# Attention and FFN block on eight cores: which queue issues the late loads, and in what order the images of the last pairs are written

**Profile.** One profiled execution on the slowest core, in us unless ns is written; L12 is line 12 of the kernel. 1 busy time (PEld: TensorE's weight loads), 2 busy tenths in 40 slices (PEclk: granted clock), 3 DMA queues, 4 the chain that ended last, 5 costly groups with the idle time before them and its releaser, 6 DMA issues.

```text
span 88.7 us, 3021 instructions; the slowest of 8 cores (87.0 to 88.7 us)
## 1 busy us (share of the span) xinstructions
PE 81.9 (92%) x1221; PEld 46.5 (52%) x1221; DVE 69.8 (79%) x221; ACT 58.0 (65%) x91; POOL 28.1 (32%) x62
## 2 busy tenths in 40 slices
PE   5999998999998998999999599999999899999950
PEld 2434643446234434456446286446586597955840
DVE  4684599998899969979989779999929905886680
ACT  0556852474989984488897479897597970058820
POOL 7604898899941010010063030060010450000000
PEclk9999999999999999999999999999999999999999
DMA  1960635796792559437447950000000010000003
GB/s 13 183 166 10 103 110 52 70 216 136 164 192 54 34 116 221 108 97 49 100 82 133 168 107 1 2 7 6 22 15 0 7 25 8 0 0 0 0 6 112
DMA packets 8858, 6.42 MB, mean 72 GB/s; under 512 B 2876, under 2 KB 8604, under 8 KB 8844
## 3 DMA queue, kind: packets, MB, share of 16 engines
q1 hardware_dynamic: 8364, 5.90, 35.8%
q10 hardware_dynamic: 480, 0.33, 1.1%
HBM read 4.60 MB, written 1.48 MB: 69 GB/s over the span
## 4 chain that ended last, share of the span: by engine, by line
PE 46%; SPq 14%; DVE 13%; DMA 12%; ACT 9%; issue 3%; DVEq 0%; ACTq 0%
PE ps_out L706 9%; PE ps_exp L671 9%; SPq L486 8%; DMA bias_tab<-bias_line_dram 8%; PE ps_max L576 7%; DVE ps_max L1076 6%; PE ps_max L615 6%; ACT probs L885 5%; DMA q_stack<-shift_rows 4%; PE ps_exp L678 4%; PE ps_max L846 2%; PE ps_misc L706 2%; SPq L491 2%; SPq L496 2%; ACT parts L924 2%
## 5 line engine op out<-in xcount | busy, mean ns | idle before, releaser
L1076 DVE CUSTOM_DVE_ANT_0 ps_max<-ps_max,bias_tab 128x512 f32<-128x512 f32 x64 | 42.8, 705 | 4.4 <-PE ps_max L615 2.3
L885 ACT ACTIVATE probs<-ps_exp 128x1024 f32<-128x1024 f32 x32 | 32.6, 1025 | 9.3 <-PE ps_exp L678 8.9
L615 PE MATMUL ps_max<-k_stack,q_stack 96*32 96x512 bf16 x256 | 27.1, 384 | 1.1 <-DVE maxes L1076 0.5
L671 PE MATMUL ps_exp<-q_stack,k_stack 116*32 116x512 bf16 x256 | 26.3, 381 | 1.3 <-DMA q_stack<-shift_rows 0.9
L678 PE MATMUL ps_exp<-band_tab,bc_bits 96*32 96x128 bf16 (+4 forms) x256 | 19.1, 240 | 0.0
L706 PE MATMUL ps_out<-probs,v_sb 128*32 128x256 f32 (+1 forms) x200 | 18.1, 405 | 0.0
L615 PEld LDWEIGHTS ps_max<-k_stack,q_stack 96*32 96x32 bf16 x256 | 7.6, 94 | 14.3 <-DVE maxes L1076 9.0
L1272 POOL CAST shift_parts<-maxes 128x8 bf16<-128x8 f32 x8 | 1.5, 190 | 32.7 <-issue 16.9
L671 PEld LDWEIGHTS ps_exp<-q_stack,k_stack 116*32 116x32 bf16 x256 | 8.9, 95 | 5.2 <-DMA q_stack<-shift_rows 2.1
L678 PEld LDWEIGHTS ps_exp<-band_tab,bc_bits 96*32 96x32 bf16 x256 | 9.1, 97 | 3.6
L1076 DVE DVE_READ_ACCUMULATOR2_ANT maxes<- 128x1 f32 x64 | 8.9, 139 | 0.0
(11 more groups left out here) (141 smaller groups left out, 107.4 us busy)
## 6 DMA issues: line engine op xcount, KB each, us to landing
bias_tab<-bias_line_dram SPq DMA_DIRECT2D x8, 128.0 KB, 5.1
k_stack<-k_image SPq DMA_DIRECT2D x6, 96.0 KB, 3.3
q_stack<-q_image SPq DMA_DIRECT2D x12, 48.0 KB, 3.2
band_tab<-band_line_dram SPq DMA_DIRECT2D x6, 60.0 KB, 5.1
band_tab<-band_line_dram SPq DMA_DIRECT2D x3, 120.0 KB, 3.8
w_sb<-weights SPq DMA_DIRECT2D x2, 128.0 KB, 3.9
q_stack<-qconst SPq DMA_DIRECT2D x1, 216.0 KB
k_image<-parts SPq DMA_DIRECT2D x1, 192.0 KB, 4.3
```

Source lines behind the costliest of these rows:

```text
L615: mm = pe.matmul(ps_max[n % 2][c * CHUNK:(c + 1) * CHUNK, :], q_stack[0:MAX_ROWS, 2 * p + a, first:first + CHUNK], k_stack[0:MAX_ROWS, p, ...
L671: pe.matmul(ps_exp[e % 2][c * CHUNK:(c + 1) * CHUNK, a, :], k_stack[0:EXP_ROWS, p, first:first + CHUNK], q_stack[0:EXP_ROWS, 2 * p + a, :] ...
L885: nc.scalar.activation(probs[g % 2][:, p % 2, :, kb, :], ps_exp[e % 2][:, :, :], ACT.Exp).then_inc(exped, 1)
L1076: nc.vector.tensor_tensor_reduce(ps_max[n % 2][:, :], ps_max[n % 2][:, :], window, 1.0, -3.0e38, ALU.add, ALU.max, maxes[p % 2][:, a, qb:q ...
```

**Starting point.**

| | before |
|---|---|
| times of two runs | 90.79 and 93.97 us, median 92.38 us |
| profiled execution | 90.62 us; span of the slowest core 88.7 us (all cores 87.0 to 88.7 us) |
| TensorE busy | 81.9 us (92%), granted clock full in all 40 slices |
| VectorE busy | 69.8 us (79%), of which 42.8 us are 64 maxima of 0.705 us |
| ScalarE busy | 58.0 us (65%), of which 32.6 us are 32 exponentials of 1.025 us |
| GpSimd busy | 28.1 us (32%) |
| SyncE's DMA queue | 8364 packets, 5.90 MB, 35.8% of 16 engines' span |
| chain that ended last | TensorE 46%, SyncE's issues 14%, VectorE 13%, DMA 12%, ScalarE 9% |

**Computes.**

```python
def attn(x):
    q, k, v = (heads(x @ w.T + b) for w, b in ((wq, bq), (wk, bk), (wv, bv)))
    scores = q @ k.T / sqrt(8)
    # n = query - key; bucket 0 for n <= 0, exact to 15, then logarithmic, 31 at most
    bias = rel_bias[bucket(n)]                     # one value per head
    return softmax(scores + bias) @ v @ wo.T + bo

def ffn(x):
    x_prev = shift_by_one_token(x)                 # zero ahead of the first
    xr = mu_r * x + (1 - mu_r) * x_prev
    xk = mu_k * x + (1 - mu_k) * x_prev
    return sigmoid(xr @ W_r.T) * (square(relu(xk @ W_k.T)) @ W_v.T)

x = x + attn(layernorm(x))
x = x + ffn(layernorm(x))
```

**Modification.** The constant rows of `q_stack` for pairs 2 to 7, the FFN weights and the packed output weights are issued by GpSimd, the first just ahead of the split of pair 0's shifts, the other two after the clearing of `o_packed`. On SyncE the K images of the last pairs come after the loads of pair 2, and the Q images after the loads of pair 3. The third band group, of eight heads, becomes two of four; the fourth is loaded after the shifts of pair 5.

```diff
-BAND_HEADS = (range(0, 4), range(4, 8), range(8, HEADS))
+BAND_HEADS = (range(0, 4), range(4, 8), range(8, 12), range(12, HEADS))
...
+        def load_q_const(queue, pairs):
+            queue.dma_start(q_stack[CONST_ROW:EXP_ROWS, 2 * pairs.start:2 * pairs.stop, :].bitcast(U16), bass.AP(
+                qconst.tensor, 0, [[2 * LEN, 2 * CONSTS], [0, len(pairs)], [1, 2 * LEN]])
+                            ).then_inc(q_const_loaded[int(pairs.start > 0)], 16)
...
-            load_q_const(range(0, FIRST_PAIRS))
+            load_q_const(sp, range(0, FIRST_PAIRS))
...
             sp.wait_ge(band_stored, 16)
             load_band(0)
-            for part in range(PARTS):
-                write_image(part, 1, NEXT_CHANNELS, P, image_written)
             sp.wait_ge(next_image_written[1], 16 * PARTS)
             load_k_stack(FIRST_PAIRS)
...
             load_q_stacks(FIRST_PAIRS)
             load_tab(FIRST_PAIRS)
             for part in range(PARTS):
-                write_image(part, 0, NEXT_CHANNELS, P, image_written)
+                write_image(part, 1, NEXT_CHANNELS, P, image_written)
             load_k_stack(FIRST_PAIRS + 1)
             load_q_stacks(FIRST_PAIRS + 1)
             load_tab(FIRST_PAIRS + 1)
-            load_q_const(range(FIRST_PAIRS, PAIRS))
+            for part in range(PARTS):
+                write_image(part, 0, NEXT_CHANNELS, P, image_written)
             load_band(1)
...
-                if p == FIRST_LOADED:
-                    sp.dma_start(w_sb[:, FR:FV + 1, :], weights[:, FR:FV + 1, :]).then_inc(ffn_loaded, 16)
-                elif p == FIRST_LOADED + 1:
+                if p == FIRST_LOADED + 1:
                     load_band(2)
-                elif p == FIRST_LOADED + 2:
-                    sp.dma_start(wo_packed[:, :, :], wo_rows).then_inc(wo_loaded, 16)
+                elif p == FIRST_LOADED + 3:
+                    load_band(3)
...
+            load_q_const(pool, range(FIRST_PAIRS, PAIRS))
             split_shift(0)
             for p in range(4, PAIRS):
                 fill_near(p)
 
             nc.gpsimd.memset(o_packed[:, :], 0.0).then_inc(o_packed_zeroed, 1)
+            pool.dma_start(w_sb[:, FR:FV + 1, :], weights[:, FR:FV + 1, :]).then_inc(ffn_loaded, 16)
+            pool.dma_start(wo_packed[:, :, :], wo_rows).then_inc(wo_loaded, 16)
```

More of the change, by code:

```diff
@@ L473, in load_band @@
                         [[1, CHUNK], [BAND_LINE, end - first], [1, BAND]])).then_inc(band_loaded[n], 16)
[L475 to L478, removed]
             def write_image(part, t, first, end, written):
```

**Effect.** Slower: a run takes 4.2% more time than it did.

The change made the kernel slower: median 95.97 us (93.91 to 97.79, 11 runs) against 91.03 us (89.97 to 93.97, 10 runs) for the kernel before beside it. The ratio is 1.042 with a 95% interval of 1.033 to 1.050.

A forecast was written before the change was run, and what follows sets the result against it. VectorE's row maxima were taken to pace the kernel from about 20 us. From about 90.7 us, 0.9 + 0.4 us gained and 0.8 + 0.2 us lost, 0.3 us in all, gave 90.5 us, range 89.2 to 92.5.

The forecast's parts named there:

- GpSimd's splits: Splits of shifts on GpSimd, delayed by its new issues of constants and weights: 0.8 + 0.2 us lost.
- Pair 3's window: Bias window on SyncE's queue, 1 to 2 us earlier, so VectorE's 0.86 us idle before pair 3's maxima goes: 0.9 us gained.
- The first term: Constants' issue on GpSimd ahead of pair 0's split: split 0.5 to 1.0 us later, 0.8 us lost in the sum.
- The smaller third band group: TensorE's 0.9 us wait for shift rows gets a shorter queue ahead as the group halves: perhaps 0.4 us gained.
- The strongest way to the other side: Each GpSimd issue holds the engine over 1 us, both splits late: 92.4 us; slower by over 2% had chance 0.15.

**Why the prediction was wrong.**

The forecast was 90.5 us, a little faster, with 89.2 to 92.5 us as its range; measured were 95.97 us in the median, and a ratio of 1.042.

**The main cause, missing from the sum.** The prediction's sum had a term for a bias window, one for GpSimd's splits and one for a band load; what waits for the Q images, which the change writes later, stood in it at nothing. That is the step that failed: it asked what the moved image writes leave in front of pair 3's bias window, and not which wait further down in SyncE's program hangs on their landing. SyncE waits until the last pairs' Q images have landed before it issues pair 4's loads, and behind those in its program stand pair 2's 4 KB of shift rows, the split row maxima that TensorE's second score product needs. With the images written later, pair 4's K stack went out at 31.5 to 36.5 us instead of 28.3 to 31.4 us, the shifts came behind it, and TensorE waited for them up to 4.2 us, on 6 of 8 cores. Putting the old image order back, and nothing else, took the wait away on all cores and the ratio from 1.042 to 1.013. Issuing those shifts from ScalarE, and nothing else, took the wait down to 0.6 us at most; the ratio was 1.029, and on the late cores pair 4's stacks and window were waited for instead (0.77 and 2.60 us). In the kernel before, the new order alone brought in the same wait, up to 2.5 us, with times from 90.78 to 96.14 us.

**Pair 3's window.** The prediction had it issued 1 to 2 us earlier, as 2.94 us of K image writes would no longer stand in front of it. That failed too. The window was issued at 25.4 us before and 25.6 us after, as means of the eight cores. The K images, moved behind pair 2's loads, still stand in front of it; what left is the write of the Q images. Ahead of the window SyncE also waits for the Q images of pairs 2 and 3, and the freed time went into that wait: on core 2 their last piece took 6.2 us, and SyncE, done with pair 2's K stack at 17.56 us, went on at 21.52 us, a wait of 3.9 us instead of 0.7 (as means over the cores 3.1 instead of 0.7). On core 5, where the 0.86 us before pair 3's maxima had been read, the window did go out 0.9 us earlier and the wait was gone; on other cores it wasn't: waits for pair 3's window were 0.2 to 1.6 us on four cores before, and 0.5 and 2.5 us on two after.

**GpSimd's splits.** The prediction took 0.8 us for the issue ahead of pair 0's split and 0.2 us for the weights, 1.0 us in all. The first term's mechanism was right: TensorE waited 1.0 us for that split on six cores, 0.3 and 0.6 us on the others, and the issue held GpSimd for 0.87 us. The weights added nothing there: GpSimd still idled 0.2 us or more in front of the second split. From tile 8 to 16 the maxima took 1.0 us longer as a mean over the cores. With the images back in their old order 1.3% of the time stayed, and 1.1% with the constants moved behind the first split, where the second split came late instead. That these are all GpSimd's is not shown: in the trace with the old order, tiles 8 to 16 took 0.7 us longer than before, but tiles 40 to 48 took 0.6 us less, as means over the cores. The prediction quoted the Trainium skill, page Advanced Engine Details and Errata, section DGE: Hardware vs Software, for about 1 us to the first byte. What the trace shows is another thing, the time that an issue holds GpSimd.

**The smaller third band group.** The prediction expected 0.4 us back from a 0.9 us wait of TensorE for shift rows, as the band load in front of them halves. The gain came, and larger, but hardly for that reason. The wait, at 50.41 us on core 5, was for pair 4's rows, and the packed output weights (192 KB) went out right behind them (kernel before, SyncE's queue and TensorE):

```profile
47.13 0.62 SPq L501 DMA_DIRECT2D q_stack<-shift_rows  x1
47.78 0.46 SPq L564 DMA_DIRECT2D wo_packed<-wo_rows  x1
...
50.41 0.40 PE L671 MATMUL ps_exp<-q_stack,k_stack 116*32 116x512 bf16 x4 [0.92 <-DMA q_stack<-shift_rows]
```

Before, seven cores waited 0.3 to 1.0 us there; in the changed kernel none did, and tiles 32 to 63 took 0.65 us less as a mean. With the halved band groups kept but both weights back on SyncE, five cores waited again, 0.5 to 1.3 us. With the weights on GpSimd it was at most two cores in each of five traces. So the moved weights go with the gain, and the halved load alone does not bring it; which of the two weights it is was not tried.

**The strongest way to the other side** was put down to GpSimd, at 92.4 us, with each issue over 1 us and both splits late. With the image order undone and GpSimd's issues kept the kernel took 92.06 us, near that number by luck: no issue took over 1 us, and one split was late, not both. It was the wrong rival to stop at. The weights' share beside the images could not be sized: without them at 26 us the quickest runs came to 91.28 us (back on SyncE) and 92.40 us (later), where the changed kernel never got under 93.91 us, but the medians stayed at 93.98 and 95.48 us. In the two traces without them pair 4's K stack went out 2.6 and 1.3 us sooner, as means over the cores.

**What to carry to other kernels.**

When a transfer is put later in a queue, don't ask only what now comes ahead of it: look for the wait on its landing further down in the same queue, and for the small, urgent transfers behind that wait. A few KB that the critical engine waits for belong on a queue that never waits for bulk data. An engine's idle share of two thirds doesn't make its issues free, if they stand just ahead of the one small operation that the others wait for.

**What was not expected of the hardware.**

A DMA issue on GpSimd held it as an operation does: 0.87 us for 216 KB of constants, 0.60 and 0.55 us for 192 KB each, on every core, against 0.39 to 0.50 us on SyncE in the kernel before. Their landings in the crowded stretch took 4.3 to 6.8 us for the constants, and 4.6 us each for the weights on core 5 but 7.7 and 8.4 us on core 1, and 9.2 and 9.1 us on core 6, cores whose Q images were late as well.

Issued behind pair 4's 320 KB on SyncE's queue, the 4 KB of shift rows landed in 2.0 to 2.1 us on four cores, in 2.5 us on core 7 and in 3.88 us on core 1; from ScalarE's queue it was 1.9 to 2.5 us on the eight cores. So on most cores the other queue saved the time until the issue, up to 2.2 us, and not the time to land; why core 1 took so long stays open. The Trainium skill, page DMA: Bandwidth & Descriptors, section Queues, rings and completion order, says that SyncE and ScalarE have one ring each on each of the same 16 DMA engines, and that an engine takes a ring's descriptors in ring order. That the order in the ring made the rows late, no run here shows.

A long wait of TensorE brought a second loss. On core 1 (windows: us, busy time of the engines, granted clock, DMA share, GB/s):

```profile
33.00:38.00 5.00, 4.84 (x85) 2.08 (x85) 4.51 (x15) 3.89 (x5) 0.39 (x2) 1.00 0.69 175
38.00:42.00 4.00, 0.00 (x0) 0.00 (x0) 0.68 (x3) 0.00 (x0) 0.00 (x0) 0.70 0.71 102
42.00:47.00 5.00, 4.92 (x63) 3.80 (x67) 2.19 (x6) 1.96 (x3) 0.39 (x2) 0.56 0.29 29
47.00:60.00 13.00, 12.92 (x271) 8.45 (x266) 12.07 (x41) 10.77 (x14) 3.12 (x9) 1.00 0.33 68
```

TensorE did nothing for 4 us, the granted clock fell from 2.4 GHz during that time, and for most of the next 5 us, with TensorE busy again, it stood at the lower level, 1.2 GHz (mean 0.56 of full). Tiles 32 to 40 took 6.46 us there, against 5.81 us on core 2, whose 1.94 us of waiting left its clock alone. Tiles 24 to 32 took 11.89 us, against 6.23 us on cores 3 and 5, which didn't wait: 5.66 us more, of which the wait is 4.24; on core 2 it was 8.14 us, 1.91 us more than 6.23 and no more than its wait. So the lower clock cost this core about 2 us in all, an estimate from these figures (1.4 and 0.65 us).
